# Splitting the key preparation by batch and moving the row transposes ahead of the attention transposes in a cross-attention and mixture-of-experts kernel

## The chip, the cores and the metric

The kernel runs on one core of a Trainium2 chip. The metric is the device time in microseconds (us). Most executions of one kernel agree within 0.3%. The engines named below are TensorE (PE in the rows, with PEld for its weight loads), VectorE (DVE), ScalarE (ACT), GpSimd (POOL) and SyncE (SP), which only issues DMAs.

## The reference

A batch of 4 sequences with 1024 rows of 256 numbers attends to 77 context rows for each batch, and then passes a feed-forward stage with one shared expert and the two best of 7 routed experts. Everything is float32.

```python
x = x + xattn(layernorm(x), ctx_768, mask, Wq, Wk, Wv, Wo)
#   q = x @ Wq (16 heads of 16), k = context @ Wk, v = context @ Wv
#   scores = where(mask, q k^T / 4, -max); attn = softmax(scores); out = (attn v) @ Wo
x = x + ffn(layernorm(x), shared, routed, router_w)
#   shared expert: silu(g) * up @ down.T;  routed: top 2 of 7 by softmax(logits)
```

A key that the mask forbids is replaced by the mean of the allowed keys of its batch (`drop`, `kmean`, `fill`), and its value and its softmax weight are cleared, which gives the same result.

## The kernel before, in words

There are two stages. Stage A takes the 4096 rows in 32 tiles of 128 and does everything up to the second layer norm. Stage B multiplies blocks of 256 rows with the experts' weights. The engines' programs are written out by hand, each in its own function, and they meet in semaphores; the order of each engine's instructions is the order in which the code stands.

Stage A is a software pipeline. In step i, `tile(k)` is tile i+k, and `has(k)` says that there is such a tile. On TensorE a step does, in this order:

1. the scores of tile i+1 (`score`, line 511), which need its queries `qT` and the batch's `keys`, then the transposed scores of tile i (`score_T`, 519) and the subtraction of their maxima (`subtract_top`, 526);
2. `attend` for tile i-1 (535);
3. in some steps `route_group` (550) or the transpose of the logits (600); then the transposes of the normalised attention `att` of tile i-2, and after them the row transposes: `xn` of tile i+2 for the queries, `xn2` of tile i-4 for the second stage (all of them are line 554);
4. the transpose of the maxima `top` (614), the transposes of the attention sums `o_s` (618);
5. `query` for tile i+2 (542), which waits for ScalarE's copy of the transposed rows into `both_T` and for its copy of `top_T` (named hid_lo in the rows, since it lies in that buffer);
6. the output projection of tile i-2 (644), which waits for VectorE's copy `attT`; in the first steps also `project_values` (498).

VectorE does in a step: the sum `x1` of tile i-3 (969), the maxima `smax` of tile i+1 (954) and `top`, the copy `attT` (979), the statistics of the first layer norm (945 and 948), the normalisation of `att` (991 and 993), the statistics of the second layer norm, and the copy of the queries `qT` (1004), on which the next scores wait.

Before the first tile all keys of the 4 batches are projected at once (line 492, 308 columns into two banks of PSUM), masked and spread by `key_values` on 616 columns, and only then `dv_keys` lets the first scores run. The buffer `raw` holds the key weights and the masked keys at that time; SyncE therefore waits for `dv_keys` before it loads the shared expert's weights (3072 KB) into it. From the step i = 1 on GpSimd splits one thirty-second of those weights (a piece) per step into a high and a low part (429 and 431); stage B needs all of them.

Of the kernel before, what the change touches and what calls it, by code (L numbers as in the profile page):

```python
# [23 lines left out]
ALU = mybir.AluOpType  # L24
# [56 lines left out]
def program(nc, x, ctx_w, mask, mask_t, experts, consts, token_no, pads, out):  # L81
# [5 lines left out]
    with ExitStack() as stack:  # L87
# [124 lines left out]
        dv_vals, dv_minus, po_clear = (sem(n) for n in ("dv_vals", "dv_minus", "po_clear"))  # L212
        ld_xa, ld_xr = sems("ld_xa", UNROLL), sems("ld_xr", 2)
# [97 lines left out]
        def _(sp):  # L311
# [5 lines left out]
            load_x(1)  # L317
            sp.dma_start(consts_s[:, FIRST_CONSTS:], consts[:, FIRST_CONSTS:]).then_inc(ld_const, 16)
            load_x(2)
            load_x(3)  # L320
# [80 lines left out]
        def _(po):  # L401
# [13 lines left out]
            def step(s, has, tile):  # L415
# [8 lines left out]
                for n in range(tile(-1), tile(-1) + 1 + (tile(-1) == TILES - 2)):  # L424
                    if 0 <= n < TILES and tile(-1) < TILES - 1:
                        part = cut(n * PIECE, PIECE)
                        if n == 0:
                            po.wait_ge(ld_raw0, 16)
                        po.tensor_copy(w_hi[0][:, part], raw[:, part]).then_inc(po_whi, 1)
                        po.wait_ge(po_whi, n + 1)  # L430
                        po.tensor_tensor(w_lo[0][:, part], raw[:, part], w_hi[0][:, part].bitcast(F32), ALU.subtract).then_inc(po_wlo, 1)
# [53 lines left out]
        def _(pe):  # L485
# [4 lines left out]
            for h in range(KT):  # L490
                for k, kp in ((0, P), (1, DC - P)):
                    last = mm(ps[:, h, 0:B * M], wk_s[0:kp, k, cut(h * P, P)], ctx_s[0:kp, k, :],  # L492
                              start=k == 0, stop=k == 1)
            last.then_inc(pe_keys, 1)
# [44 lines left out]
            def query():  # L539
                for half in range(KT):  # L540
                    for k in range(KT):
                        i = mm(ps[:, G0 + 3, cut(P + half * P, P)], wq_s[:, k, cut(half * P, P)], xnT[:, k, :],  # L542
                               start=k == 0, stop=k == KT - 1)
                i.then_inc(pe_qp, 1)
# [12 lines left out]
            def step(s, has, tile, batch):  # L557
                if has(1):
                    pe.wait_ge(dv_qt, tile(1) + 1)
                    if tile(1) == 0:  # L560
                        pe.wait_ge(dv_keys, 1)
# [669 lines left out]
```

## Time and profile before

| what | value |
|---|---|
| median of 3 runs | 1210.6 us (1208.03 to 1211.51) |
| profiled execution | 1206.39 us, span 1204.6 us |
| busy share of the span | TensorE 95%, its weight loads 92%, VectorE 49%, ScalarE 38%, GpSimd 30% |
| mean granted clock of TensorE | 0.993 |
| stage A | from 0 to some 252 us, 32 tiles, 6.84 us for a plain step |

The profile comes from one execution. In its timeline a row has the start in us, the time in us, the engine, the line, the operation and its operands, the number of instructions that were merged, and in brackets the idle time of the engine before it, with what ended it. A busy TensorE is not one at its peak: its instructions are pipelined and overlap, so that a row can start before the one above it has ended.

### The profile page before, as it was taken

Reading aid. Unit: us, or ns where it says so; the run is one execution under the profiler, and the core shown is the slowest. Engines: PE = TensorE matmul, PEld = TensorE weight load, DVE = VectorE, ACT = ScalarE, POOL = GpSimd, SP = SyncE. Lnnn points to the kernel's source line nnn. Section 1 sums busy time; section 2 is a strip of 40 time slices with the busy share of each in tenths; the row PEclk is TensorE's granted clock in tenths of the full one; section 3 lists DMA queues with packets and bytes.
Section 4 is the critical chain, followed back from the end, with each engine's and each line's share of the span. In section 5 each row is a group of like instructions: output and inputs, shape, how many; then the busy total and the mean of one; then the engine's idle time right before and its main releaser. Section 6 shows DMA issues by size and latency. Waiting matters only on the chain.

```text
span 1204.6 us, 29979 instructions
## 1 busy us (share of the span) xinstructions
PE 1149.9 (95%) x11602; PEld 1104.6 (92%) x11603; DVE 586.6 (49%) x1285; ACT 457.1 (38%) x810; POOL 359.3 (30%) x473
## 2 busy tenths in 40 slices
PE   5999999979999999999999999999999999999995
PEld 3778778779999999998999999999999999999995
DVE  4667677637533333354346354543346346343342
ACT  1566666654332233243225243432233234223221
POOL 1244344320477200003223323133223223223222
PEclk9999999999999999999999999999999999999998
DMA  5133333242422111114212433322124121112111
GB/s 207 47 95 98 99 94 98 78 151 91 150 54 53 40 39 52 52 27 145 28 29 36 132 79 88 109 48 32 21 34 135 23 34 31 26 31 35 22 31 18
DMA packets 66729, 81.00 MB, mean 67 GB/s; under 512 B 18136, under 2 KB 60632, under 8 KB 65624
## 3 DMA queue, kind: packets, MB, share of 16 engines
q1 hardware_dynamic: 48976, 41.13, 11.6%
q0 software_dynamic: 16160, 19.22, 9.9%
q10 hardware_dynamic: 1528, 19.75, 4.2%
q8 instruction: 45, 0.74, 0.3%
q14 instruction: 20, 0.16, 0.1%
HBM read 53.26 MB, written 27.03 MB: 67 GB/s over the span
## 4 chain that ended last, share of the span: by engine, by line
PE 90%; issue 3%; DMA 2%; ACT 2%; DVE 1%; POOL 1%; POOLq 0%; ACTq 0%; DVEq 0%
PE ps L686 48%; PE ps L672 24%; PE ps L542 3%; PE ps L519 3%; PE ps L535 2%; PE ps L644 2%; PE ps L554 2%; PE ps L511 2%; PE ps L658 1%; DMA out_rows<-arena,rows_s 1%; PE ps L526 1%; ACT hid_lo L734 1%; DMA routes<-in_ctx_w 1%; ACT both_T L734 0%; PE ps L492 0%
## 5 line engine op out<-in xcount | busy, mean ns | idle before, releaser
L686 PE MATMUL ps<-xT_hi,w_hi 128*128 128x256 f32 x1664 | 472.1, 284 | 2.8 <-DVE arena L1040 2.8
L686 PE MATMUL ps<-xT_hi,w_lo 128*128 128x256 f32 x1664 | 471.6, 283 | 0.0
L686 PE MATMUL ps<-xT_lo,w_hi 128*128 128x256 f32 x1664 | 471.6, 283 | 0.0
L803 ACT ACTIVATE arena<-ps 128x512 f32<-128x512 f32 x208 | 124.5, 598 | 534.8 <-PE ps L686 534.8
L686 PEld LDWEIGHTS ps<-xT_hi,w_hi 128*128 128x128 f32 x1664 | 320.2, 192 | 3.2 <-issue 2.2
L686 PEld LDWEIGHTS ps<-xT_hi,w_lo 128*128 128x128 f32 x1664 | 320.2, 192 | 0.0
L686 PEld LDWEIGHTS ps<-xT_lo,w_hi 128*128 128x128 f32 x1664 | 320.1, 192 | 0.1
L1040 DVE TENSOR_TENSOR arena<-arena,ps 128x512 f32<-128x512 f32 x208 | 142.8, 687 | 329.6 <-PE ps L686 326.0
L452 POOL DMA_INDIRECT out_rows<-arena,rows_s x74 | 119.4, 1614 | 433.0 <-DVE rows_s L1063 388.4
L672 PE MATMUL ps<-w_hi,hid_hi 128*128 128x256 f32 x832 | 239.2, 287 | 0.2 <-issue 0.2
L672 PE MATMUL ps<-w_lo,hid_hi 128*128 128x256 f32 x832 | 235.9, 284 | 0.0
L672 PE MATMUL ps<-w_hi,hid_lo 128*128 128x256 f32 x832 | 235.9, 283 | 0.0
L672 PEld LDWEIGHTS ps<-w_hi,hid_hi 128*128 128x128 f32 x832 | 160.2, 193 | 0.6 <-issue 0.6
L672 PEld LDWEIGHTS ps<-w_hi,hid_lo 128*128 128x128 f32 x832 | 160.2, 193 | 0.0
L672 PEld LDWEIGHTS ps<-w_lo,hid_hi 128*128 128x128 f32 x832 | 160.0, 192 | 0.0
L734 ACT ACTIVATE hid_hi<-arena 128x512 fp32r<-128x512 f32 x208 | 130.4, 627 | 59.4 <-DVE arena L1040 59.4
L1034 DVE TENSOR_TENSOR hid_lo<-arena,hid_hi 128x512 fp32r<-128x512 f32 x208 | 142.7, 686 | 5.3
L466 POOL DMA_INDIRECT arena<-xn_d,slots_g x72 | 75.3, 1046 | 172.3 <-DMA slots_g<-table_d 139.3
L442 POOL DMA_INDIRECT table_d<-pay,pos x64 | 66.2, 1035 | 72.4 <-DVE routes L1140 53.2
L1062 DVE TENSOR_SCALAR arena<-ps,slots_m 128x256 f32<-128x256 f32 x72 | 31.5, 479 | 108.3 <-PE ps L672 99.4
L954 DVE TENSOR_REDUCE smax<-ps 128x4 f32<-128x308 f32 x128 | 52.3, 470 | 9.3 <-PE ps L511 9.3
L404 POOL TENSOR_SCALAR mv<-mv 128x1 f32<-128x1 f32 x64 | 14.5, 227 | 140.7 <-DVE mv L948 138.4
(145 smaller groups left out, 1082.2 us busy)
## 6 DMA issues: line engine op xcount, KB each, us to landing
raw<-in_experts ACTq DMA_DIRECT2D x6, 3072.0 KB, 10.5
arena<-in_x SPq DMA_DIRECT2D x64, 128.0 KB, 3.5
raw<-in_experts SPq DMA_DIRECT2D x2, 3072.0 KB, 10.1
x_d<-x SPq DMA_DIRECT2D x32, 128.0 KB, 3.7
xn_d<-xn SPq DMA_DIRECT2D x32, 128.0 KB, 3.2
xT_d<-both_T SPq DMA_DIRECT2D x32, 128.0 KB, 2.1
arena<-xT_d SPq DMA_DIRECT2D x16, 256.0 KB
arena<-x_d SPq DMA_DIRECT2D x16, 256.0 KB, 2.9
```

The source lines that it names most:

```text
L442: po.indirect_dma_start(out=table_d, out_offset=bass.IndirectOffsetOnAxis(ap=pos[:, k, t:t + 1], axis=0), in_=pay[:, k, t, :], in_offset=N ...
L452: po.indirect_dma_start(out=out, out_offset=bass.IndirectOffsetOnAxis(ap=rows_s[:, t:t + 1], axis=0), in_=y[:, t, :], in_offset=None, comp ...
L466: po.indirect_dma_start(out=xin[:, t, :], out_offset=None, in_=xn2_d, in_offset=bass.IndirectOffsetOnAxis(ap=slots_g[:, t, 0:1], axis=0)). ...
L519: mm(ps[0:M, S0 + j, cut(q * P, P)], keys[row_group(j), batch, q // 2, cut(q % 2 * M, M)], qT[row_group(j), slot, cut(q // 2 * P, P)], sta ...
L542: i = mm(ps[:, G0 + 3, cut(P + half * P, P)], wq_s[:, k, cut(half * P, P)], xnT[:, k, :], start=k == 0, stop=k == KT - 1)
L672: i = mm(ps[:, Y_BANK + t, 0:D], a[:, f, cut(t * P, P)], w[par][:, cut(o, D)], start=f == 0 and n == 0, stop=f == FT - 1 and n == 2)
L686: i = mm(ps[:, bank, cut(f * BLK, BLK)], w[par][:, cut(o, P)], a[:, k, :], start=k == 0 and n == 0, stop=k == KT - 1 and n == 2)
L734: return nc.scalar.activation(dst, src, ACT.Copy)
L803: nc.scalar.activation(gate[:, p % 2, :], ps[:, GATE + p % 2, :], ACT.Silu).then_inc(b_silu[p], 1)
L954: V.tensor_reduce(smax[:, j, :], ps[:, G0 + j, 0:4 * M].rearrange("p (q k) -> p q k", k=M), AX.X, ALU.max).then_inc(dv_max, 1)
L1034: V.tensor_tensor(hid_lo[:, pair, :], hid[:, pair, :], hid_hi[:, pair, :].bitcast(F32), ALU.subtract).then_inc(b_hlo[p], 1)
L1040: V.tensor_tensor(hid[:, cut(2 * p, 2), :].rearrange("p f n -> p (f n)"), gate[:, p % 2, :], ps[:, UP + p % 2, :], ALU.mult).then_inc(b_h[ ...
```

## The change

- The key projection takes the columns of batch 0 alone at the beginning (`project_keys(G0, ...)`); the other three batches' columns follow behind the first tile's scores, into the banks S0 and S0+1.
- `key_values(b)` prepares one batch: batch 0 before the first tile, the others at the end of the steps 0, 1 and 2. `mask_keys` masks the projected keys in two parts.
- `project_values(0)` and `lay_values(0)` move from before the first scores to behind the second query.
- In the step, the row transposes (`xn`, `xn2`) stand ahead of the logits' work and of the transposes of `att`. `query` writes to another bank (G0+2) and no longer waits for `ac_top`; `score` takes that wait over, for the tile before.
- ScalarE issues the loads of the key weights and of the context ahead of the masks; SyncE issues all four loads of `x` ahead of the second part of the constants. `key_masks` on VectorE comes behind the first tile's statistics, and a part of `constants` moves to step 3 (`late_constants`).
- The load of the shared expert's weights moves to step 3, behind the preparation of the last batch's keys; GpSimd starts on its pieces in step 7 and does 4 in 3 steps.

On TensorE the rows at the start of the program, before the change (`routes` holds the context and its weights, `raw` the key weights, `arena` the rows `xn`):

```order
L492 MATMUL ps<-routes,raw 128x308 x4
L554 MATMUL ps<-consts_s,arena 128x128 x2
L542 MATMUL ps<-both_T,consts_s 128x128 x4
L498 MATMUL ps<-routes 77x256 x2
L511 MATMUL ps<-keys,qT 128x154 x8
L554 MATMUL ps<-consts_s,arena 128x128 x2
L614 MATMUL ps<-consts_s,top 128x128
L542 MATMUL ps<-both_T,consts_s 128x128 x4
L511 MATMUL ps<-keys,qT 128x154 x8
```

The same place after the change:

```order
2 L498 MATMUL ps<-routes,raw 128x77 [waits ld_keys]
3 L498 MATMUL ps<-routes,raw 128x77 x3
7 L550 MATMUL ps<-both_T,consts_s 128x128 x3
8 L519 MATMUL ps<-keys,qT 128x154 [waits dv_keys,dv_qt]
9 L519 MATMUL ps<-keys,qT 128x154 x7
10 L498 MATMUL ps<-routes,raw 128x231 x4
15 L550 MATMUL ps<-both_T,consts_s 128x128 x3
16 L506 MATMUL ps<-routes 77x256 [waits ld_values]
17 L506 MATMUL ps<-routes 77x256
18 L519 MATMUL ps<-keys,qT 128x154 [waits ac_top,dv_qt]
```

The first projection has 77 columns and 231 follow the first scores; the values' projection now stands between the second query and the second scores.

On TensorE a plain step from `attend` on, before:

```order
129 L535 MATMUL ps<-arena,vals 32x128 x16
130 L554 MATMUL ps<-consts_s,att 128x128 x2
131 L554 MATMUL ps<-consts_s,arena 128x128 x2
132 L554 MATMUL ps<-consts_s,xn 128x128 x2
133 L614 MATMUL ps<-consts_s,top 128x128
134 L618 MATMUL ps<-consts_s,arena 128x128 x4
135 L542 MATMUL ps<-both_T,consts_s 128x128 x4
```

and after:

```order
130 L543 MATMUL ps<-arena,vals 32x128 x16
131 L562 MATMUL ps<-consts_s,arena 128x128 x2
132 L562 MATMUL ps<-consts_s,xn 128x128 x2
133 L562 MATMUL ps<-consts_s,att 128x128 x2
134 L629 MATMUL ps<-consts_s,top 128x128
135 L633 MATMUL ps<-consts_s,arena 128x128 x4
136 L550 MATMUL ps<-both_T,consts_s 128x128 x4
```

The pair on `att` went from the first to the third place of the transposes.

On VectorE the end of step 2 and the start of step 3 after the change (`raw` and `scratch` are the masked keys and their sums, `x` is `x1`); before it, the row L969 followed the two rows on `vals` directly:

```order
74 L957 TENSOR_SCALAR vals<-ps,scratch 77x16x16
75 L959 COPY vals<-scratch 77x16
76 L945 TENSOR_REDUCE scratch<-raw 128x2
77 L946 TENSOR_SCALAR scratch<-scratch 128x2
78 L947 TENSOR_TENSOR raw<-raw,scratch 128x2x77
79 L948 TENSOR_TENSOR raw<-raw 128x2x77
80 L950 TENSOR_SCALAR keys<-raw,parity 128x2x77 x2
81 L987 TENSOR_TENSOR x<-ps,arena 128x256
```

Six instructions of `key_values(3)` stand ahead of the sum `x1` of tile 0. The core of the diff:

```diff
-            sp.wait_ge(dv_keys, 1)
-            sp.dma_start(raw[:], experts[0]).then_inc(ld_raw0, 16)
             def step(s, has, tile):
                 if has(-3):
+                    if tile(-3) == 0:
+                        sp.wait_ge(dv_keys, B)
+                        sp.dma_start(raw[:], experts[0]).then_inc(ld_raw0, 16)
                     sp.wait_ge(dv_x1, tile(-3) + 1)
...
+            project_keys(G0, cut(0, M))
...
+                    if has(0):
+                        pe.wait_ge(ac_top, tile(0) + 1)
                     score(batch(1), (s + 1) % 2)
+                    if tile(1) == 0:
+                        project_keys(S0, slice(M, B * M))
...
+                if has(-2):
+                    pe.wait_ge(dv_norm, tile(-2) + 1)
+                    if grouped(tile(-1)):
+                        pe.wait_ge(dv_rt, tile(-1) // GROUP - 1)
+                        nc.tensor.transpose(ps[:, banks(tile(0))[0], cut(D, P)], logits_T, ident_s)
+                    transpose_rows(ps[:, banks(tile(0))[0], 0:D], att[:]).then_inc(pe_ot, 1)
...
                 if has(2):
                     pe.wait_ge(ac_rows, tile(2) + 1)
-                    if has(1):
-                        pe.wait_ge(ac_top, tile(1) + 1)
                     query()
-                    if tile(2) == 0:
-                        pe.wait_ge(ld_values, 16)
-                        project_values(0)
...
+            def key_values(b):
+                part = cut(b * M, M)
+                link(V.tensor_reduce(ksum[:, :, b], keys_m[:, :, part], AX.X, ALU.add))
+                link(V.tensor_scalar(kmean[:, :, b], ksum[:, :, b], rcount[:, b:b + 1], None, ALU.mult))
+                link(V.tensor_tensor(fill[:, :, part], drop[:, :, part], bc(kmean[:, :, b], 2, M), ALU.mult))
+                link(V.tensor_tensor(keys_m[:, :, part], keys_m[:, :, part], fill[:, :, part], ALU.add))
                 for e in range(2):
+                    i = V.tensor_scalar(keys[:, b, :, cut(e * M, M)], keys_m[:, :, part], parity[:, e:e + 1], None, ALU.mult)
                 i.then_inc(dv_keys, 1)
...
+                if has(0) and tile(0) < B - 1:
+                    key_values(tile(0) + 1)
```

## Rows read from the trace of the kernel before

**Rows 1.** The page: engines' shares of the chain that ended last.

```profile
PE 90%; issue 3%; DMA 2%; ACT 2%; DVE 1%; POOL 1%; POOLq 0%; ACTq 0%; DVEq 0%
```

**Rows 2.** Waits, 60 to 225 us: waiter, awaited, us in total, times, longest.

```profile
PE ps L542 <- ACT hid_lo L734: 9.3, 24, 0.4
DVE x L969 <- PE ps L644: 12.8, 24, 0.5
```

**Rows 3.** Timeline of TensorE, one plain step.

```profile
127.60 0.44 PE L554 MATMUL ps<-consts_s,att 128*128 128x128 f32 x2
...
128.09 0.38 PE L554 MATMUL ps<-consts_s,xn 128*128 128x128 f32 x2
...
129.42 1.13 PE L542 MATMUL ps<-both_T,consts_s 128*128 128x128 f32 x8 [0.38 <-ACT hid_lo L734]
130.38 1.03 PE L644 MATMUL ps<-consts_s,attT 128*128 128x256 f32 x4
131.34 0.81 PE L511 MATMUL ps<-keys,qT 32*128 32x154 f32 x16
```

**Rows 4.** Timeline of VectorE: two rows of step 5's start, then the plain step.

```profile
54.36 0.18 DVE L948 BATCH_NORM_AGGREGATE mv<-stat 128x2 f32<-128x6 f32 x1 [0.15 <-DVE stat L945]
54.46 0.39 DVE L1004 COPY qT<-ps 128x256 f32<-128x256 f32 x1
...
128.07 0.42 DVE L979 COPY attT<-ps 128x256 f32<-128x256 f32 x1 [0.65 <-PE ps L554]
...
130.28 0.18 DVE L948 BATCH_NORM_AGGREGATE mv<-stat 128x2 f32<-128x6 f32 x1 [0.15 <-DVE stat L945]
...
130.58 0.42 DVE L1004 COPY qT<-ps 128x256 f32<-128x256 f32 x1
```

**Rows 5.** Timeline of a step with `route_group`, VectorE and TensorE.

```profile
86.56 0.41 DVE L979 COPY attT<-ps 128x256 f32<-128x256 f32 x1
...
88.86 0.42 DVE L1004 COPY qT<-ps 128x256 f32<-128x256 f32 x1
...
89.62 0.81 PE L511 MATMUL ps<-keys,qT 32*128 32x154 f32 x16
```

**Rows 6.** Timeline of the beginning, VectorE.

```profile
5.89 0.17 DVE L910 CAST scratch<-mask_k 77x4 f32<-77x4 uint8 x1 [4.56 <-DMA mask_k<-in_mask_t]
...
14.94 0.80 DVE L925 TENSOR_TENSOR raw<-ps,raw 128x616 f32<-128x616 f32 x1 [3.36 <-PE ps L492]
...
18.48 0.99 DVE L931 TENSOR_SCALAR keys<-raw,parity 128x616 f32<-128x616 f32 x2
```

**Rows 7.** Timeline of the beginning, TensorE.

```profile
9.54 5.37 PE L492 MATMUL ps<-routes,raw 128*128 128x308 f32 x8 [9.54 <-DMA routes<-in_ctx_w]
...
17.86 2.12 PE L498 MATMUL ps<-routes 128*77 128x256 f32 x4
19.92 1.41 PE L511 MATMUL ps<-keys,qT 32*128 32x154 f32 x16
...
24.43 2.04 PE L542 MATMUL ps<-both_T,consts_s 128*128 128x128 f32 x8 [0.46 <-ACT hid_lo L734]
26.99 1.41 PE L511 MATMUL ps<-keys,qT 32*128 32x154 f32 x16 [0.52 <-DVE qT L1004]
```

**Rows 8.** Stretches of 1 us: engines' busy times, then clock, DMA share, GB/s.

```profile
3.00:4.00 1.00, 0.00 (x0) 0.00 (x0) 0.00 (x0) 0.77 (x1) 0.00 (x0) 1.00 0.16 31
...
5.00:6.00 1.00, 0.00 (x0) 0.00 (x0) 0.11 (x2) 0.00 (x0) 0.00 (x0) 1.00 1.00 378
```

**Rows 9.** Timeline from 48 to 50 us, where step 3 begins.

```profile
48.79 0.41 DVE L969 TENSOR_TENSOR x<-ps,arena 128x256 f32<-128x256 f32 x1
...
49.35 0.90 PE L519 MATMUL ps<-qT,keys 32*77 32x128 f32 x24 [0.33 <-DVE x L969]
```

**Rows 10.** DMA issues, 0 to 40 us: KB each, us to landing.

```profile
raw<-in_experts SPq DMA_DIRECT2D x1, 3072.0 KB, 10.0
```

**Rows 11.** Timeline of TensorE in step 32.

```profile
250.40 0.44 PE L554 MATMUL ps<-consts_s,xn 128*128 128x128 f32 x2 [1.19 <-ACT xn L737]
```

More of the change, by code:

```diff
@@ L423, in step, with pieces_until @@
                     deviation(mv2[:, (s + 1) % 2, :], po_eps2, po_pow2, po_dev2, tile(-3) + 1)
[L424 to L431, printed above, removed]
+                for n in range(pieces_until(tile(-1)), pieces_until(tile(0))):
+                    part = cut(n * PIECE, PIECE)
+                    if n == 0:
+                        po.wait_ge(ld_raw0, 16)
+                    po.tensor_copy(w_hi[0][:, part], raw[:, part]).then_inc(po_whi, 1)
+                    po.wait_ge(po_whi, n + 1)
+                    po.tensor_tensor(w_lo[0][:, part], raw[:, part], w_hi[0][:, part].bitcast(F32), ALU.subtract).then_inc(po_wlo, 1)
+            def pieces_until(i):
+                return min(TILES, max(0, (i - 6) * 4 // 3))
             phase_a(po, step, -3, TILES + 2)
@@ L489, in _, with project_keys @@
             pe.wait_ge(ld_keys, 32)
[L490 to L494, printed above, removed]
+            def project_keys(bank, part):
+                for h in range(KT):
+                    for k, kp in ((0, P), (1, DC - P)):
+                        last = mm(ps[:, bank + h, part], wk_s[0:kp, k, cut(h * P, P)], ctx_s[0:kp, k, part],
+                                  start=k == 0, stop=k == 1)
+                last.then_inc(pe_keys, 1)
+            project_keys(G0, cut(0, M))
             def project_values(b):
@@ L559, in step @@
                     pe.wait_ge(dv_qt, tile(1) + 1)
-                    if tile(1) == 0:
-                        pe.wait_ge(dv_keys, 1)
+                    if tile(1) % (TILES // B) == 0:
+                        pe.wait_ge(dv_keys, batch(1) + 1)
                     if has(-2):
@@ L571, in step @@
                         pe.wait_ge(dv_minus, 1)
+                        pe.wait_ge(dv_masked, 2)
                     if has(-1):
@@ L597, in step @@
                         route_group()
-                    if grouped(tile(-1)):
-                        pe.wait_ge(dv_rt, tile(-1) // GROUP - 1)
-                        nc.tensor.transpose(ps[:, banks(tile(0))[0], cut(D, P)], logits_T, ident_s)
-                    transpose_rows(ps[:, banks(tile(0))[0], 0:D], att[:]).then_inc(pe_ot, 1)
                 if has(2) or has(-LX):
@@ L645, in step @@
                     last.then_inc(pe_wo, 1)
-                if has(1) and 0 < tile(1) < B:
-                    pe.wait_ge(ac_exp, 4 * tile(0) + 3)
+                if has(1) and tile(1) < B:
+                    if tile(1) == 0:
+                        pe.wait_ge(ld_values, 16)
+                    else:
+                        pe.wait_ge(ac_exp, 4 * tile(0) + 3)
                     project_values(tile(1))
@@ L998, in step @@
                     norm_stats(x1[:, (s + 1) % 2, :], stat2[:, (s + 1) % 2, :], mv2[:, (s + 1) % 2, :], dv_bn2, dv_ag2, n)
-                if has(2) and not has(1):
+                if tile(3) == 0:
+                    key_masks()
+                if tile(2) == 0:
                     constants()
-                    key_values()
+                    mask_keys(G0, cut(0, M))
+                    key_values(0)
                 if has(2):
                     dv.wait_ge(pe_qp, tile(2) + 1)
-                    V.tensor_copy(qT[:, s % 2, :], ps[:, G0 + 3, cut(P, D)]).then_inc(dv_qt, 1)
-                if has(2) and tile(2) == 0:
-                    lay_values(0)
-                if has(1) and 0 < tile(1) < B:
+                    V.tensor_copy(qT[:, s % 2, :], ps[:, G0 + 2, 0:D]).then_inc(dv_qt, 1)
+                if tile(1) == 0:
+                    mask_keys(S0, slice(M, B * M))
+                if has(1) and tile(1) < B:
                     lay_values(tile(1))
+                if has(0) and tile(0) < B - 1:
+                    key_values(tile(0) + 1)
+                if tile(0) == B - 1:
+                    late_constants()
                 if has(-LX) and tile(-LX) >= GROUPED:
```

32 lines of the change are left out of this document (13 added, 19 removed).

## The prediction, made before the changed kernel was run

> **What bounds the kernel now.** I read the chain of waits by engine first: TensorE holds 90% of it [rows 1]. The change leaves stage B's instructions alone, so only time won or lost in stage A's 252 us counts, and it is handed on whole. Next came the waits inside stage A. TensorE has one wait that recurs: in 24 steps `query` sat idle for ScalarE's copy of the maxima, 9.3 us in all, 0.38 to 0.40 each [rows 2, 3]. VectorE waits elsewhere, and of its waits the one that matters here is before `attT`, 0.65 us in a plain step [rows 4]. Last, the beginning: the first scores start at 19.92 us, behind a projection of 5.37 us that starts at 9.54, when its load has landed [rows 7].
>
> **The row transposes moved forward.** In the plain step the three pairs of transposes start at 127.60 (`att`) and end with `xn2` at 128.09 + 0.38 = 128.47; `att` is done at 127.60 + 0.44 = 128.04, and VectorE's copy `attT` starts at 128.07 [rows 3, 4]. `query` then waits until 129.42. After the change `both_T` is ready about as soon as TensorE reaches `query`, and the 0.38 us go. What is late next is `qT`. The pair on `att` now ends third, at 128.47, so `attT` starts at 128.50, 0.43 later. From its start VectorE needs 2.31 us to `qT`: 130.28 − 128.07 = 2.21 to the second aggregate, and `qT` can start 0.10 behind that, as it did at 54.46 [rows 4]. So `qT` starts at 128.50 + 2.31 = 130.81, ends 0.42 later at 131.23, and the scores start some 0.10 behind that (26.99 in the head was released by a `qT` too): 131.33, against 131.34 before [rows 3]. Before, the scores followed the output projection (130.38 + 1.03 = 131.41, overlapping), with both spare times on VectorE's side: 0.20 before `qT` and 0.34 behind its end. The change spends them. The wait moves from `query` to the scores and its length stays: 0.0 us in 15 plain steps.
>
> In the 6 steps with `route_group` VectorE had less spare: `attT` at 86.56, `qT` at 88.86, scores at 89.62 [rows 5]. With `attT` at 86.99 and the 2.27 that such a step needs (2.30 less 0.03 idle), `qT` ends at 89.68 and the scores start at 89.78: 0.16 later. The 6 steps with the logits' transpose have a spare between the two, 0.06 later. Together 6 × 0.16 + 6 × 0.06 = 1.3, rounded to **+1.2 us**. The 0.10 from `qT` to the scores lies between 0.06 and 0.14, so over 27 steps this term lies between +0.1 and +2.3.
>
> **The beginning.** ScalarE issues the key loads before the masks. Between 3 and 4 us the DMA engines were 16% busy at 31 GB/s, and from 5 us on full at 378 GB/s [rows 8]; the masks held the queue in that quiet time, and landed at 5.89 [rows 6]. The key loads (564 KB) now share the start with `x` and the first constants, some 1.1 MB in all, 2.9 us at that rate: TensorE starts at 5 to 6 instead of 9.54. Four projections of 77 columns take some 2.0 us (their weight loads bound them) instead of 5.37. That is covered, since the masks are now last: I put them at 8.5, 3 us behind the keys, as long as they took before. Then VectorE has key_masks 2.25, statistics 0.67, constants 0.75, masking 0.25, `key_values(0)` 1.45, `qT` with its hand-over 0.55: first scores at 8.5 + 5.9 = 14.4, say 14.5. Term **−5.4 us**. The masks between 7.5 and 9.9 give first scores at 13.5 to 15.9, −6.4 to −4.0.
>
> The Trainium skill, "DMA: Bandwidth & Descriptors", § Issuing engines are not separate DMA queues, says that DMAs of all issuing engines run on the same 16 engines and interleave. By it the masks would share with everything that SyncE has issued, and come at 9.9 rather than 8.5; the sum would be 1.4 us higher. The 16% before 4 us [rows 8] do not decide it, since there was no load beside the masks.
>
> `key_values` on one batch has no row. Its six instructions treat 2 or 154 numbers per partition, so each lies between 0.18 (an aggregate) and 0.42 (256 numbers, `attT`) [rows 4]; 616 numbers took 0.80 [rows 6]. With a wait of 0.05 to 0.1 between dependent ones that is 1.1 to 2.6. I take 1.45, near the lower end: 154 is a quarter of 616, and two are tiny.
>
> **Behind the first scores.** TensorE now projects 231 columns there: 5.37 × 231/308 = 4.0 us [rows 7]. Before, the second scores came 26.99 − 19.92 = 7.07 behind the first. Now: scores 1.2, projection 4.0, transposes 0.65, the copy and `top` 0.5, `query` 2.0, the values' projection 1.95 (it was hidden before the first scores; half of rows 7's 2.12 is one matmul) make 10.3. Term **+3.2 us**. All of it at the low clock: `query`'s 8 instructions took 2.04 at 24.43 and 1.13 at 129.42 [rows 3, 7], about the ratio of 1.2 and 2.4 GHz, although the clock column reads 1.00 in both places.
>
> **Three steps with `key_values`.** At the end of the steps 0, 1 and 2 it stands ahead of the next maxima. In steps 1 and 2 the maxima come 1.3 later; VectorE had room for most of it, and `top` reaches TensorE 0.5 late: 2 × 0.5. In step 3 it also stands ahead of the sum `x1` of tile 0, which ran at 48.79, and the transposed scores waited for exactly that until 49.35 [rows 9]; there nothing hides it: +1.4. Term **+2.4 us**, 1.3 to 5.7 with the bounds 1.1 and 2.6. The constants moved to step 3 (0.65) fall into the 0.54 idle before `x1` [rows 2]: nothing.
>
> **The weights' load.** 3072 KB landed 10.0 us after issue [rows 10], with nothing else waiting. It is now issued in step 3, some 2 us behind the start of the scores of tile 4; SyncE's load for `x1` of tile 2 and the store of tile 0's `x1` are queued behind it and are needed 11.6 us after it. I cost it at nothing. GpSimd has its pieces from step 7 on and is done one step earlier: nothing.
>
> **The end of stage A.** In step 32 the transposes of `xn2` wait 1.19 us for ScalarE, until 250.40 [rows 11]. `route_group` and the transposes of `att` stood before that wait and filled it; now they stand behind it: 0.62 + 0.44 less what overlaps, **+0.6 us** (0.2 to 1.0).
>
> **Sum:** −5.4 + 3.2 + 2.4 + 1.2 + 0.6 = +2.0. The profiled execution of 1206.39 becomes 1208.4; it is 4.2 below the median of 1210.6, so the median becomes 1212.6.
>
> **Rivals.**
>
> *The wait of 0.38 is won.* If VectorE reaches `qT` 0.3 us earlier than I have it, the steps shorten by up to 0.38: 27 × 0.38 = 10.3 instead of the +1.2. Sum 2.0 − 1.2 − 10.3 = −9.5, or 1201; half of it is 1206. For it speaks that `query` is the only recurring wait of TensorE [rows 2]; against it the 2.31 us without a gap on VectorE [rows 4]. Chance 0.14.
>
> *The clock rises earlier.* The projection of 231 columns, behind scores and ahead of others, keeps TensorE busy. If it brings the high level at about 20 us instead of behind 27, where the scores took 1.41 against 0.81 in the plain step [rows 3, 7], the parts behind it halve: 1.0 of `query`, 0.9 of the values, 1.9 of the scores of step 0, together −3.8: 1208.8. Against it: 5.37 us of the same matmuls without a break left the `query`s at the low level [rows 7]. The Trainium skill, "TensorE: Matmul & The Clock Gate", Part 1, says that the low clock is the default and that activity releases it; by that rule this rival would be the forecast. Chance 0.15.
>
> *VectorE is full, slower.* `key_values` stands before work that TensorE waits for in three steps. If its six instructions cost 2.6 us and not 1.45, the first scores come 1.15 later and the three steps cost 5.7: 2.0 + 1.15 + 3.3 = +6.5, 1217. It decides from about 2.0 us on (+4). For it: each instruction waits for the one before; against it the 0.80 for 616 numbers [rows 6]. Chance 0.18.
>
> *The weights' load holds `x1`.* If what is queued behind it lands at 10.0 + 3.7, the latency of such a small transfer alone, `x1` of tile 2 comes 2.1 us late: 1214.7. Chance 0.08.
>
> **How the numbers follow.** The forecast has 0.45; with the terms' bounds its own range is 1209 to 1216. A change of 0.3% is 3.6 us, about what a measurement of this kernel tells from none: 1207.0 to 1214.2. The forecast gives 0.29 to no change, 0.14 to slower and 0.02 to faster; the won wait 0.14 to faster; the clock 0.05 to faster and 0.10 to none; the full VectorE 0.16 to slower and 0.02 to none; the load 0.05 to slower and 0.03 to none. Together faster 0.21, same 0.44, slower 0.35. The range 1204 to 1218 leaves out the fully won wait and the far ends.
>
> **What the changed profile would show.** Right: the first scores near 14.5 and the second near 24.8; a plain step of 6.84 as before; idle time of TensorE before the scores of some 0.3 us for `qT` and none before `query`; in step 3 the transposed scores more than 1 us behind the scores' end for `x1`. Wrong: steps of 6.5 us; masks landed before 7 or behind 10 us; `query` behind the second row transposes at 1.1 instead of 2.0 us.

## The result: 0.5% faster, where no change was forecast

The changed kernel takes 1204.05 us (median of 6 runs, 1200.12 to 1205.62), the kernel before on the same chip 1210.01 us (6 runs, 1208.03 to 1211.51). The ratio is 0.9948, with a 95% interval of 0.9934 to 0.9963. When both were run again it was 0.9966 (0.9956 to 0.9976), 1203.71 against 1208.08 us. So the change gains 4 to 6 us. The forecast was 1212.6 us; it gave 0.44 to no change, 0.35 to slower and 0.21 to faster. The time lies at the lowest end of the range, 1204.

The profiled execution took 1204.88 us, with a span of 1203.0 us. The profile of before took 1206.39 us and was faster than all runs of its first set. So the two profiles stand 1.5 us apart, and the medians 6.0.

The first view is the page: the shares of the chain that ended last. Second, the waits between 60 and 220 us (waiter, awaited, us in total, times, longest), both of the changed kernel.

```profile
PE 87%; DVE 7%; issue 3%; DMA 1%; ACT 1%; POOL 0%; POOLq 0%; DVEq 0%; ACTq 0%
...
DVE smax L972 <- PE ps L519: 13.7, 24, 0.6
PEld ps L519 <- DVE qT L1025: 17.6, 23, 0.9
PE ps L519 <- DVE qT L1025: 8.3, 23, 0.5
```

VectorE had 1% of the chain [rows 1] and has 7% now. TensorE's wait for ScalarE before `query` [rows 2] is gone; in its place the scores wait for `qT`. One plain step of the changed kernel, TensorE first (start, duration), then VectorE:

```profile
126.54 0.81 PE L519 MATMUL ps<-keys,qT 32*128 32x154 f32 x16 [0.47 <-DVE qT L1025]
127.17 1.05 PE L527 MATMUL ps<-qT,keys 32*77 32x128 f32 x32
...
129.43 0.44 PE L562 MATMUL ps<-consts_s,arena 128*128 128x128 f32 x2
...
130.78 1.16 PE L550 MATMUL ps<-both_T,consts_s 128*128 128x128 f32 x8
...
133.07 0.81 PE L519 MATMUL ps<-keys,qT 32*128 32x154 f32 x16 [0.27 <-DVE qT L1025]
...
126.41 0.41 DVE L987 TENSOR_TENSOR x<-ps,arena 128x256 f32<-128x256 f32 x1
...
130.34 0.42 DVE L997 COPY attT<-ps 128x256 f32<-128x256 f32 x1 [0.88 <-PE ps L562]
...
132.62 0.39 DVE L1025 COPY qT<-ps 128x256 f32<-128x256 f32 x1
```

From scores to scores it is 133.07 − 126.54 = 6.53 us. Before it was 6.84: scores at 124.50 and 131.34 [rows 3]. The steps with the logits' transpose went from 6.95 to 6.73, those with `route_group` from 7.28 to 7.17.

The places where scores start give the balance of stage A (the slow first steps, then the loop, then the end):

| Place | before | after | gap before | gap after | measured | forecast |
|---|---|---|---|---|---|---|
| first scores | 19.92 | 15.10 | | | −4.8 | −5.4 |
| second scores | 26.99 | 25.80 | 7.07 | 10.70 | +3.6 | +3.2 |
| step 0 | 34.38 | 32.95 | 7.39 | 7.15 | −0.2 | 0 |
| steps 1 and 2 | 48.21 | 48.09 | 13.83 | 15.14 | +1.3 | +1.0 |
| step 3 | 54.99 | 59.25 | 6.78 | 11.16 | +4.4 | +1.4 |
| 26 later steps, to the last scores | 236.19 | 233.81 | 181.20 | 174.56 | −6.6 | +1.2 |
| end of stage A (`xn2` in step 32) | 250.40 | 248.01 | 14.21 | 14.20 | 0.0 | +0.6 |
| sum | | | | | −2.4 | +2.0 |

The forecast counted 27 later steps; between these two places lie 26. They add up from the kinds: 14 × 0.31 + 6 × 0.22 + 6 × 0.11 = 6.3, and the last of them gives some 0.5 more (6.20 us against 6.95), while the first gives less (6.72 against 6.82). The largest loss is step 3. Its lines on TensorE and VectorE, and two stretches of 5 us (busy time of PE, PEld, DVE, ACT, POOL with counts; then clock, DMA share, GB/s):

```profile
48.09 0.81 PE L519 MATMUL ps<-keys,qT 32*128 32x154 f32 x16
50.97 2.01 PE L527 MATMUL ps<-qT,keys 32*77 32x128 f32 x32 [2.08 <-DVE x L987]
...
53.40 1.93 PE L543 MATMUL ps<-arena,vals 77*32 77x128 f32 x32
...
48.67 0.30 DVE L945 TENSOR_REDUCE scratch<-raw 128x2 f32<-128x154 f32 x1
...
49.98 0.51 DVE L950 TENSOR_SCALAR keys<-raw,parity 128x154 f32<-128x154 f32 x2
50.41 0.41 DVE L987 TENSOR_TENSOR x<-ps,arena 128x256 f32<-128x256 f32 x1
...
50.00:55.00 5.00, 4.03 (x80) 3.73 (x80) 2.71 (x9) 1.08 (x2) 0.00 (x0) 0.57 0.69 246
55.00:60.00 5.00, 5.00 (x45) 4.21 (x38) 3.10 (x14) 2.82 (x6) 1.83 (x5) 0.74 0.95 401
```

`key_values(3)` runs from 48.67 to 50.41 ahead of the sum `x1`, and TensorE is idle for 2.08 us. Behind the wait the same 32 transposes of scores take 2.01 us instead of 1.05: the granted clock was 0.57 and then 0.74 in these stretches, which is the lower of TensorE's two levels (1.2 against 2.4 GHz) for most of the time.

The beginning came nearly as forecast:

```profile
5.70 2.62 PE L498 MATMUL ps<-routes,raw 128*128 128x77 f32 x8 [5.70 <-DMA routes<-in_ctx_w]
15.10 1.41 PE L519 MATMUL ps<-keys,qT 32*128 32x154 f32 x16 [3.62 <-DVE qT L1025]
16.45 4.34 PE L498 MATMUL ps<-routes,raw 128*128 128x231 f32 x8
21.88 2.07 PE L550 MATMUL ps<-both_T,consts_s 128*128 128x128 f32 x8 [0.26 <-ACT both_T L747]
...
25.80 1.41 PE L519 MATMUL ps<-keys,qT 32*128 32x154 f32 x16
...
8.81 0.17 DVE L924 CAST scratch<-mask_k 77x4 f32<-77x4 uint8 x1 [4.21 <-DMA mask_k<-in_mask_t]
```

The masks now end the wait of VectorE at 8.81, where they had ended it at 5.89 [rows 6]. The scores at 25.80 still take 1.41 us, as the two in [rows 7], so the low clock lasted as long as forecast.

### The profile page after: what moved, and what is told of

Its sections match the earlier page's. It is cut to its first block, busy times and chain, and to the rows that moved or that the text cites. A ratio compares the mean times of both kernels' runs of the same rounds, so it can differ in the third digit from the quotient of the medians.

```text
span 1203.0 us, 30021 instructions
## 1 busy us (share of the span) xinstructions
PE 1150.0 (96%) x11610; PEld 1110.9 (92%) x11611; DVE 586.8 (49%) x1304; ACT 455.6 (38%) x810; POOL 359.8 (30%) x473
## 4 chain that ended last, share of the span: by engine, by line
PE 87%; DVE 7%; issue 3%; DMA 1%; ACT 1%; POOL 0%; POOLq 0%; DVEq 0%; ACTq 0%
PE ps L699 49%; PE ps L685 25%; PE ps L543 3%; PE ps L527 2%; PE ps L562 2%; PE ps L519 2%; DVE stat L963 2%; PE ps L671 1%; DVE att L1011 1%; DVE qT L1025 1%; PE ps L534 1%; DVE mv L966 1%; PE ps L550 1%; DMA mask_k<-in_mask_t 1%; DVE attT L997 0%
```

## The experiments

Two questions stood after the result: which part of the change shortened the step, and what the other part (keys projected and prepared in pieces) costs. Every ratio below is against the kernel before in the same set of runs. It took 1207.43 us beside the first four experiments, 1207.21 beside `key_values(3)` alone, the first run of the added matmuls and the two with `qT` moved, and 1208.08 beside the four others. The times expected for the first four were reckoned from the 1210 us of the result, some 2.6 us more than this kernel took beside them.

### Only the new bank and place of the wait

```diff
 # kernel before
-i = mm(ps[:, G0 + 3, cut(P + half * P, P)], wq_s[...], xnT[...], ...)
+i = mm(ps[:, G0 + 2, cut(half * P, P)], wq_s[...], xnT[...], ...)
...
+if has(0):
+    pe.wait_ge(ac_top, tile(0) + 1)      # ahead of score()
...
-if has(1):
-    pe.wait_ge(ac_top, tile(1) + 1)      # ahead of query()
```

> The kernel before, with one part of the change: query writes to the bank G0+2 and no longer waits for the copy of the maxima (the scores of the next step take that wait). The order of the transposes stays. Theory A (the step is set by the loop query, output projection, x1, transposed scores, so that what query gains is handed on): query starts 0.24 us earlier, as soon as both_T is copied, and x1 and the transposed scores with it; a plain step goes from 6.84 to 6.60 us, the whole to about 1204. Theory B (the gain of the change comes from the moved row transposes): query still waits for both_T, a plain step stays within 0.1 of 6.84 and the time within 3 us of before. Theory C (my prediction's: VectorE's chain from attT to qT sets the scores): that chain has 0.2 us to give, so 6.60 to 6.7.

Measured: 1199.88 us, ratio 0.9943 (0.9931 to 0.9956). A plain step takes 6.61 us, one with the logits' transpose 6.72, one with `route_group` 7.05. The transposes stand where they stood before. Most of the gain of the loop is here already, 0.23 of 0.31 us in a plain step. Theory A and theory C both allowed 6.60, so the length alone does not tell them apart; the rows do. TensorE and VectorE of this kernel at the beginning of a step:

```profile
126.55 0.81 PE L511 MATMUL ps<-keys,qT 32*128 32x154 f32 x16
127.33 1.06 PE L519 MATMUL ps<-qT,keys 32*77 32x128 f32 x29
...
131.21 1.16 PE L542 MATMUL ps<-both_T,consts_s 128*128 128x128 f32 x8
...
133.17 0.81 PE L511 MATMUL ps<-keys,qT 32*128 32x154 f32 x16
...
126.76 0.43 DVE L969 TENSOR_TENSOR x<-ps,arena 128x256 f32<-128x256 f32 x1 [0.54 <-PE ps L644]
```

`query` starts 131.21 − 126.55 = 4.66 us behind the scores; before it was 129.42 − 124.50 = 4.92. What it releases is the output projection, then `x1` on VectorE, then the transposed scores, which start when `x1` ends: 126.76 + 0.43 = 127.19, and 127.33. No recurring wait of the scores' matmuls for `qT` shows in this kernel. Its last scores start 8.2 us sooner than before: 6.0 of it lies in the 26 later steps, 1.6 ahead of the second scores. A part of that 1.6 is the clock and not the edit: two transposes at 22.13 took 0.44 us, in the kernel before 0.69 at 22.70.

### The bank and the transposes, without the split of the keys

```diff
 # the experiment above, and:
-transpose_rows(ps[...], att[:]).then_inc(pe_ot, 1)    # ahead of the row transposes
...
+transpose_rows(ps[...], att[:]).then_inc(pe_ot, 1)    # behind them, with its wait
```

> The kernel before with the row transposes moved ahead of the attention transposes and query in its new bank; the keys at the beginning as before. Theory A: steps of 6.53, 6.73 and 7.17 us as in the changed kernel, in all about 6.5 us less than before (1203.5), and no stall in step 3. If instead the steps stay at 6.84 (my prediction's sum), 1211.

Measured: 1200.13 us, ratio 0.9937 (0.9924 to 0.9949). The steps are 6.53, 6.73 and 7.17 us, those of the changed kernel exactly. So the moved transposes give 0.08 us in a plain step, nothing in one with the logits, and take 0.12 in one with `route_group`. The last scores start at 227.90 against 227.96 without the move, and the two ratios have overlapping intervals. So the row transposes moved forward are worth nothing measurable; the bank and the wait, changed with them, are what counts.

### Only the split of the keys

```diff
 # changed kernel: query's bank, its wait and the order of the transposes as before
-i = mm(ps[:, G0 + 2, cut(half * P, P)], wq_s[...], xnT[...], ...)
+i = mm(ps[:, G0 + 3, cut(P + half * P, P)], wq_s[...], xnT[...], ...)
...
```

> The changed kernel with the transposes, query's bank and its waits as before: the split keys, the DMA order, the late load alone. Theory A: first scores at 15.1 us, but the fifth some 4 us later than before, since key_values stands ahead of x1 in step 3 and TensorE's clock falls in the wait; 1212 to 1215. Rival: the split is worth what it wins at the first scores (4.8 us), 1205, and the stall in step 3 belongs to the moved transposes.

Measured: 1211.33 us, ratio 1.0031 (1.0021 to 1.0042): the split alone makes the kernel slower. Its plain step is 6.84 us. Step 3 takes 8.52 us against 6.78 before, so `key_values(3)` in that place costs 1.7 us by itself, with the clock high (1.00 in the stretch behind the wait). Step 0 takes 5.99 us, where the changed kernel needed 7.15 for the same work: here the high clock came by 25.63, where the scores took 0.81 us. One further stop shows in step 4, in the middle of a group of transposes (TensorE of this kernel, each time with a stretch below it):

```profile
49.96 1.06 PE L527 MATMUL ps<-qT,keys 32*77 32x128 f32 x29 [2.08 <-DVE x L985]
50.00:55.00 5.00, 4.98 (x99) 4.29 (x100) 3.61 (x13) 3.10 (x7) 0.79 (x2) 1.00 1.01 364
...
59.49 0.41 PE L629 MATMUL ps<-consts_s,arena 128*128 128x128 f32 x2
61.68 0.44 PE L629 MATMUL ps<-consts_s,arena 128*128 128x128 f32 x2 [1.78 <-issue]
...
59.90:61.68 1.78, 0.00 (x2) 0.00 (x1) 0.19 (x2) 1.41 (x4) 0.95 (x3) 1.00 0.95 320
```

The first line is the same wait of 2.08 us as in the changed kernel, and here the clock stayed high. The stop of 1.78 us has no releaser in the trace. While it lasts the DMA engines are busy for 0.95. The weights' load landed 11.8 us after its issue at 49.51 by the profile, but all packets during the stop are under 2 KB, where those of the load have 24: they belong to the transfers queued behind it. The changed kernel had the same 0.95 from 55 to 60 us without a stop, so whether this traffic causes it no run here shows.

### `key_values` behind the next maxima

```diff
 # changed kernel
     maximum(tile(1) + 1)
+    # step 0: key_values(1), 1: key_values(2), 2: first half of key_values(3), 3: its second half
+    # step 4: late_constants()
...
-if has(0) and tile(0) < B - 1:
-    key_values(tile(0) + 1)
-if tile(0) == B - 1:
-    late_constants()
...
-if tile(-3) == 0:                        # the weights' load
+if tile(-4) == 0:
```

> The changed kernel with key_values of batches 1 to 3 placed behind the maxima and top of the steps 0 to 3 instead of at the step's end (the last batch in two halves), the late constants behind top of step 4, and the weights' load a step later. Theory A (the wait for x1 behind key_values of batch 3 costs 2.1 us and the low clock behind it 2.5 more): step 3 takes some 6.6 us instead of 11.2, no row of low clock near 50 us, the time 3 to 5 us under the changed kernel's: about 1200. Rival (the stall comes from the weights' load or from the work itself on a full VectorE): at most 1 us under it.

Measured: 1196.47 us, ratio 0.9914 (0.9901 to 0.9926), and when it was run again, where it stood beside other kernels:

> kv_early once more, as the reference for the next: 1196 to 1197 where the kernel before has 1207, plain steps of 6.53 us.

1197.51 us, 0.9916 (0.9902 to 0.9929). Scores start at 15.17, 25.21, 31.00, 37.36, 44.51, 51.39 and 57.91. Step 3 is 6.88 us and step 4 is 6.52. The last scores start at 226.30, 7.5 us ahead of the changed kernel's and 1.6 us ahead of those without the split. Both profiles of it have the high clock in step 0 (5.79 and 5.78 us). So the idea of projecting one batch first gains something, if what is left of it is kept out of the way of `x1` and the maxima: 3.7 us by the medians (1196.47 against 1200.13), 2.8 by the ratios, whose intervals just touch, and 1.6 us in stage A of the profiles, where the clock at the beginning differed too (step 0 took 5.79 us against 6.91). The rest of the 3.7 lies behind the last scores (968.3 us of span there against 970.4), where the two kernels do the same work; two profiles of one kernel, that with the added matmuls below, differ there by 2.6 us. In the changed kernel the same idea costs 1.3 to 3.5 us (0.9948 and 0.9966 against 0.9937), and the smaller figure lies within the intervals.

The edit also issues the weights' load and the late constants a step later, and no run takes these apart from the place of `key_values`. Of the 7.5 us, 4.3 are step 3 and 1.6 the steps 1 and 2; 2.0 are the clock at the beginning (second scores 10.04 us behind the first instead of 10.70, and step 0), which came high sooner in this profile.

### `key_values(3)` alone behind the maxima

```diff
 # changed kernel
     maximum(tile(1) + 1)
+    if tile(0) == B - 1:
+        key_values(B - 1)
...
-if has(0) and tile(0) < B - 1:
+if has(0) and tile(0) < B - 2:
...
-if tile(-3) == 0:                        # the weights' load
+if tile(-4) == 0:
```

> The changed kernel with key_values of the last batch alone moved: from the end of step 2 to behind the maxima and top of step 3, so that it no longer stands ahead of x1; the weights' load is a step later for it. Theory A: the 2.08 us wait goes, step 3 takes 7.4 to 8.2 us (1.8 us of VectorE work now stand ahead of attT, which has 0.9 us to spare), no low clock there, 3 us under the changed kernel: about 1200 to 1201. My prediction priced the wait at 1.4 alone: then 1.4 less at most.

Measured: 1199.66 us, ratio 0.9942 (0.993 to 0.9955). Step 3 falls to 7.33 us, and the last scores start at 227.62. This one edit takes back 3.8 of the 4.4 us of step 3 in the first profile, 2.9 of the 3.5 in the second. Up to step 3 it does the same work as the changed kernel; that its second scores come 9.94 us behind the first and step 0 takes 5.76 us, together 2.1 us less, is the clock and not the edit.

### TensorE kept busy in step 3

```diff
 # changed kernel, ahead of the wait for x1 in step 3; the sums go to a bank that nobody reads
+if tile(0) == 3:
+    for _ in range(4):
+        mm(ps[:, S0 + 1, 0:D], wq_s[:, 0, 0:P], wo_s[:, 0, :], start=True, stop=True)
```

> The changed kernel with four matmuls of 256 columns added on TensorE in step 3, ahead of the wait for x1 of tile 0; their result is not used. They fill the 2.08 us in which TensorE waits there. Theory A (the wait costs its length, and the idle time in it costs again, since TensorE's clock falls to 1.2 GHz for the next 6.8 us): no low clock near 50 us, step 3 takes 8.5 to 8.9 us instead of 11.16, the time is 1 to 2.5 us under the changed kernel's. Rival (the long rows behind the wait are slow for another reason, such as the weights' load): step 3 stays at 11 us or grows.

> The filler once more beside the changed kernel: four unused matmuls of 256 columns in the 2.08 us of waiting in step 3. Theory A: step 3 takes 8.5 us again and no low clock lies near 50 us; the median is 0.5 to 2.6 us under the changed kernel's of the same chip, according to how often that kernel's clock falls there. Rival (the fall came by chance in one profile and decides nothing): the two are equal.

> The changed kernel itself once more, on the same chip as the next three. Its step 3 again takes 11.2 us in the profile if TensorE's clock falls in the wait for x1, or 8.5 to 8.9 if it holds; with theory A (the fall costs 2.6 us and comes in some executions only, depending on when the idle time falls) its times spread over 3 to 5 us, about 1201 to 1205.

The question was whether the idle time in step 3 brings the clock down. Measured: 1201.27 us (0.9947, 0.9935 to 0.9959), and again 1202.11 (0.9955, 0.9941 to 0.9968), beside the changed kernel's 1203.71 (0.9966, 0.9956 to 0.9976) in the set of the second. TensorE and the stretch of the kernel with the added matmuls:

```profile
48.99 1.99 PE L589 MATMUL ps<-consts_s 128*128 128x256 f32 x8
51.05 1.11 PE L527 MATMUL ps<-qT,keys 32*77 32x128 f32 x32
...
50.00:55.00 5.00, 4.92 (x98) 3.96 (x97) 3.62 (x13) 2.53 (x7) 0.00 (x0) 1.00 0.68 241
```

The second profile of the changed kernel:

```profile
50.89 1.90 PE L527 MATMUL ps<-qT,keys 32*77 32x128 f32 x30 [2.08 <-DVE x L987]
...
50.00:55.00 5.00, 4.11 (x82) 3.75 (x83) 2.63 (x9) 1.12 (x3) 0.00 (x0) 0.66 0.78 275
```

With the added matmuls the clock is 1.00, the transposed scores take 1.11 us and step 3 takes 8.54 and 8.55 us. Without them it took 11.16 and 10.23. The transposed scores start 2.80 us behind the scores at 48.25, and without the added matmuls 2.88 behind, so all but 0.1 of the 1.7 to 2.6 us comes from the clock. The medians say less: the intervals of the ratios overlap, and the gain is 0.1%, 1.6 us between 1202.11 and 1203.71. Two things in the traces can hide it. The kernel with the split alone had the same idle time and kept its clock, so the loss need not come in every execution. And the clock differs elsewhere: step 0, in which these two kernels are the same, took 7.15 us in the first profile with the added matmuls and 8.72 in the second. How often the changed kernel loses its clock in step 3 stays open; both of its profiles show it.

### `qT` ahead of the second statistics

```diff
 # the kernel with key_values behind the maxima; in the steps that also have scores to come
+V.tensor_copy(qT[...], ps[:, G0 + 2, 0:D]).then_inc(dv_qt, 1)
 norm_stats(x1[...], ...)
...
-V.tensor_copy(qT[...], ps[:, G0 + 2, 0:D]).then_inc(dv_qt, 1)
```

> The kernel kv_early with VectorE's copy of the queries moved ahead of the second layer norm's statistics in each step. Theory A (since the change the chain attT to qT on VectorE sets the scores): qT comes 0.6 us earlier, the scores go back to following the output projection, x1 becomes the next bound, a plain step takes 6.3 us instead of 6.53, in all 5 to 6 us less: about 1191. Rival (TensorE's own work sets the step): 6.5 and no gain over 1196.5.

> The kernel before with the same move of the copy of the queries. Theory A (in the kernel before that chain had 0.2 us to spare ahead of qT and 0.3 behind it): plain steps stay at 6.84 us, the time within 2 us of before. Rival (VectorE's chain set the step before the change too, as my prediction's sum assumed for the changed kernel with the same slack): steps below 6.7.

The second one is the same edit on the kernel before. Measured: 1196.98 us (0.9914, 0.9901 to 0.9927) for the first, which is its parent's ratio, and 1211.74 us (1.0039, 1.0024 to 1.0054) for the second. I had not expected either: I forecast shorter steps for the first and nothing for the second. TensorE and VectorE of the kernel before with the edit, in a plain step:

```profile
133.37 0.81 PE L511 MATMUL ps<-keys,qT 32*128 32x154 f32 x16
134.30 1.06 PE L519 MATMUL ps<-qT,keys 32*77 32x128 f32 x29
...
140.37 0.81 PE L511 MATMUL ps<-keys,qT 32*128 32x154 f32 x16
...
133.73 0.42 DVE L969 TENSOR_TENSOR x<-ps,arena 128x256 f32<-128x256 f32 x1
```

This is what settled the cause. `qT` comes no sooner: it copies what `query` wrote, and starts 1.17 us behind it (139.61 and 138.44) where it started 1.16 behind it. But `x1` now runs behind the statistics: it starts 0.36 us behind the scores instead of 0.21, the transposed scores start 0.93 behind them instead of 0.78, and a plain step takes 7.00 us instead of 6.84. So a delay of `x1` by 0.15 us is handed on whole: in the kernel before the loop through `x1` was the bound.

In the first kernel `qT` does come sooner, 1.20 us behind `query` instead of 1.84. But `x1` starts 0.36 us behind the scores there too (126.22 and 125.86), and the transposed scores follow it at 126.79. One bound was loosened and the other tightened, and plain steps take between 6.54 and 6.73 us.

### The second statistics ahead of `attT`

```diff
 # the kernel with key_values behind the maxima
     maximum(tile(1) + 1)
+    if has(-3):
+        norm_stats(x1[...], stat2[...], mv2[...], dv_bn2, dv_ag2, n)
...
-if has(-3):                              # between attT and qT
-    norm_stats(x1[...], stat2[...], mv2[...], dv_bn2, dv_ag2, n)
```

> kv_early with the second layer norm's statistics moved from ahead of the queries' copy to behind top, where VectorE waits 0.9 us for the attention transposes. Theory A (two bounds stand close together: the chain attT to qT on VectorE, and the loop output projection, x1, transposed scores): both are loosened, since qT comes 0.6 us earlier and x1 is not held by the statistics as in qt_first; a plain step goes from 6.53 to 6.35 us and the time to 1191 to 1193. Rival (TensorE's work sets 6.53): no change from kv_early.

Measured: 1189.65 us (1189.13 to 1191.43), ratio 0.9854 (0.9839 to 0.9869). It is the fastest version, 1.5% faster than before and 1.2% than the changed kernel (1189.65 against 1203.71 in the same set). I expected 1191 to 1193 and a plain step of 6.35. A plain step takes 6.40 us, one with the logits 6.47, one with `route_group` 6.84. VectorE and TensorE:

```profile
126.86 0.42 DVE L1011 COPY attT<-ps 128x256 f32<-128x256 f32 x1 [0.41 <-PE ps L562]
...
128.49 0.42 DVE L1035 COPY qT<-ps 128x256 f32<-128x256 f32 x1
...
129.25 0.81 PE L519 MATMUL ps<-keys,qT 32*128 32x154 f32 x16
...
129.45 0.43 DVE L993 TENSOR_TENSOR x<-ps,arena 128x256 f32<-128x256 f32 x1 [0.54 <-PE ps L654]
...
130.03 1.07 PE L527 MATMUL ps<-qT,keys 32*77 32x128 f32 x29
```

From `attT` to `qT` it is 128.49 − 126.86 = 1.63 us instead of 2.28. `qT` ends at 128.91, and the scores start 0.34 behind it: TensorE no longer waits for it. The bound is once more `x1`, which starts when the output projection ends and holds the transposed scores to 130.03, 0.78 behind the scores.

## Why the prediction was wrong, point by point

**The plain step: the term that failed (0.0 forecast, −0.31 measured).** The forecast followed one chain, `att` to `attT` to `qT` to scores, and placed `qT` in it well. `attT` starts 0.91 us behind the first transpose now (130.34 − 129.43) and 0.47 before, so 0.44 later against 0.43 forecast. From `attT` to `qT` it is 2.28 us against 2.31. The wait moved to the scores with the length foretold. What failed is the step "the scores followed the output projection, with both spare times on VectorE's side": I took the start of the scores as the fixed point of the step and asked only what could delay it. I did not ask what holds the work behind the scores. The step of before and of after, cut at the same five places (the first transpose is that of `att` before and that of `xn` after):

| From, to | before | after |
|---|---|---|
| scores, transposed scores | 0.78 | 0.63 |
| transposed scores, first transpose | 2.32 | 2.26 |
| first transpose, `attT` | 0.47 | 0.91 |
| `attT`, `qT` | 2.51 | 2.28 |
| `qT`, scores | 0.76 | 0.45 |
| step | 6.84 | 6.53 |

The forecast kept the first transpose where it was, 3.10 us behind the scores (127.60 and 124.50), and so came to a step of 6.83 (131.33 − 124.50). Now it starts 2.89 behind them. Of these 0.21 us, 0.15 lie between the scores and the transposed scores, where `x1` had held TensorE, and 0.06 in the stretch behind, for which the rows name no cause. The other 0.09 of the miss are small: the 2.28 us from `attT` to `qT` against 2.31, and the scores 0.45 behind the start of `qT` against 0.52.

Here is the row of before that the forecast left out when it called `query` the only recurring wait of TensorE, with what it waited for (TensorE's weight loads and matmuls, then VectorE):

```profile
132.09 0.91 PEld L519 LDWEIGHTS ps<-qT,keys 32*77 32x77 f32 x32 [0.17 <-issue]
132.12 1.06 PE L519 MATMUL ps<-qT,keys 32*77 32x128 f32 x29
...
131.55 0.42 DVE L969 TENSOR_TENSOR x<-ps,arena 128x256 f32<-128x256 f32 x1 [0.54 <-PE ps L644]
```

In the waits of that kernel, between 60 and 225 us, it stands once for all steps:

```profile
PEld ps L519 <- issue: 4.1, 24, 0.2
```

`x1` ends at 131.97, and the weights of the transposed scores start 0.12 behind it, at 132.09. The profile calls the idle 0.17 us "issue"; in the experiment that delays `x1` the same row has 7.8 us in 23 waits, twice as much, so it was the wait for `x1`. The 0.54 of VectorE before `x1` [rows 2] I had read as spare time of VectorE. It was the other half of the same loop: `query`, output projection, `x1`, transposed scores, and round to `query`. This loop was the bound of before, and the 0.38 us before `query` stood in it. With `query` earlier, `x1` starts at 126.41 before the scores do, and the loop through `qT` becomes the bound, at 6.53.

**The other steps.** For the logits' steps I had +0.06 and measured −0.22, for those with `route_group` +0.16 and −0.11 (the two make +1.3, and I put down +1.2). Here the sign of my reasoning was right in one place: moving the transposes costs 0.12 us in the steps with `route_group` (7.17 against 7.05). The new place of the wait for the maxima gives more than that.

**The beginning.** Right in mechanism and near in size. TensorE started at 5.70 (5 to 6), and its first projection took 2.62 us (2.0) without being missed. The masks landed at 8.81, between the 8.5 of an order behind the keys and the 9.9 of full sharing; the masking of the keys took 0.35 us (0.25), `key_values(0)` 1.75 (1.45), and the first scores came at 15.10 (14.5). In `key_values` the operations on 154 numbers per partition take 0.30 to 0.32 us each, the one on 2 numbers 0.23, and the last pair 0.51. The second scores came 10.70 behind (10.3): the projection of 231 columns took 4.34 us and not 4.0. The terms are −4.8 and +3.6 instead of −5.4 and +3.2, together 1.0 us worse.

**`key_values` in three steps.** Steps 1 and 2 grew by 0.69 and 0.62 us (0.5 each). For step 3 the mechanism was right, the sum `x1` late by `key_values(3)`, and the price by itself 1.7 us (1.4). The term's upper bound adds up to 5.9 and not 5.7. What was missing is that the idle time of 2.08 us can cost the clock: the step grew by 4.4 us in one profile, and was 10.23 us long, 3.5 more than before, in the other.

**The weights' load.** No wait for `x1`'s tile showed in the changed kernel, as forecast: the sums `x1` of tiles 1 and 2 start at 59.44 and 65.84 with no idle time before them. The constants moved to step 3, put at nothing, ended right ahead of the first of these; step 4 took 6.72 us, in the kernel without the split 6.53. No run has them alone.

**The end of stage A.** Forecast +0.6, measured 0.0 (248.01 − 233.81 against 250.40 − 236.19). `route_group` was not moved behind the row transposes, as I had it; it stands ahead of the wait for ScalarE as before. What moved is the transpose of `att` alone, and the step's wait of 1.57 us instead of 1.19 [rows 11] holds its 0.38.

**From the profile to the median.** The forecast added the 4.2 us by which the profile of before lies under its median. The changed kernel's profile lies 0.8 above its own. So of the miss of 8.5 us, 5.0 come from this step and 3.5 from the sum: 4.4 in stage A, less 0.9 behind it. In the three later sets before had medians of 1207.2 to 1208.1, so 1210.6 was a high one; why, no run shows. That the changed kernel's profile would lie as far under its median was an assumption, with no mechanism behind it.

That the miss is not larger is luck. The later steps came out 7.8 us better than forecast (−6.6 for +1.2), and step 3 came out 3.0 worse, 2.6 of it by the clock, which was in no term of that step.

**The rivals.** "The wait of 0.38 is won" gave nearly the right length of the step (6.84 − 0.38 = 6.46, measured 6.53) and, for half of the gain, 1206. Its condition did not hold: VectorE reached `qT` 0.03 us sooner behind `attT` than I had it, not 0.3 (and the 2.31 us were not without a gap: they hold two waits of VectorE for its own statistics, 0.16 and 0.15). Half of the gain came from where the row above shows it. "The clock rises earlier" did not happen in the two profiles of the changed kernel (scores of 1.41 us at 25.80 and at 25.70). It did in the split alone, in both profiles with `key_values` behind the maxima and in those of the three kernels made from the changed one by moving `key_values(3)`, `qT` or the statistics: there step 0 took 5.76 to 5.99 us instead of 7.15. Why it came sooner in these is open. "VectorE is full, slower" did not hold either: `key_values` took 1.75 us, under the 2.0 from which it decides. The split alone is slower all the same (1.0031), by the idle time in step 3 and, in its one profile, a stop in step 4 that I had not foreseen.

## What to carry to other kernels

Before a step is priced, close every loop through it: start at each engine's recurring idle time, also one of 0.1 to 0.2 us on the weight loads that the profile calls "issue", and compare its end with the end of the last thing that this instruction needs. Two bounds that lie close together, like `qT` and `x1` here, hide each other: an edit that loosens one by tightening the other shows nothing (`qT` first, 0.9914 as without it), and one that puts the same work into idle time ahead of both does (statistics first, 0.9854). Work that is cut into pieces belongs behind the instruction for which the longest queue waits: with `key_values` ahead of `x1` and the maxima the split of the keys cost 1.3 to 3.5 us, and with it behind them the split gained 2.8 to 3.7, of which the profiles show 1.6 in the stage that was changed.

## What the runs showed of the hardware

A single idle time of 2.08 us of TensorE, ahead of dense work, was followed by a granted clock of 0.57 and 0.66 in the next stretch in both profiles of the changed kernel, and by 1.00 in that of the split alone. With matmuls in its place the clock was 1.00 both times. Why the idle time came out two ways no run here settles. The Trainium skill, "TensorE: Matmul & The Clock Gate", says in Part 1 that the low clock is the default and that activity releases it. Both results for the filled step agree.

TensorE stopped for 1.78 us in the middle of a group of transposes with no releaser, while the transfers queued behind the weights' load kept the DMA engines busy for 0.95 of the time. It was seen in one kernel, and its cause is open.

The high clock at the beginning came at different places in executions of the same work: step 0 of the changed kernel and of those equal to it up to there took 7.15, 7.16, 7.15 and 8.72 us, and in the kernel that moves `key_values(3)` alone 5.76. Differences of 1 to 2 us between single profiles of this kernel are no evidence for an edit; the medians and the later steps are.
